# GNN attention kernel: one gathered tile in 64 is fetched by SyncE, row by row

### What does this kernel compute?

```python
h = jnp.maximum(_layernorm(x, axis=-1), 0.0)
h = (h @ W_node.T).reshape(num_nodes, H, HD)            # 4 heads of 32
e = (edge_attr_64 @ W_edge.T).reshape(num_edges, H, HD)
h_src = h[src]
h_tgt = h[tgt]
att = jnp.sum(jnp.concatenate([h_src, h_tgt, e], axis=-1) * a, axis=-1)
att = jnp.where(att > 0, att, 0.2 * att)
m = jnp.maximum(segment_max(att, tgt), 0.0)
ex = jnp.exp(att - m[tgt])
denom = segment_sum(ex, tgt) + (num_edges - deg)[:, None] * jnp.exp(-m)
h_prime = segment_sum((ex / denom[tgt])[:, :, None] * h_src, tgt)
return x + h_prime
```

### What does the change do?

In every second super from the fourth (number 3) on, the first tile of the last group is not gathered by GpSimd; these are 25 tiles. SyncE fetches that tile's 128 rows with 128 plain DMAs of 528 bytes, each from an address in a register. The row numbers come in as a new input, are multiplied by 528 once on VectorE and put into HBM; 128 byte offsets at a time are then brought to SBUF, and SyncE loads 16 of them into registers and issues 16 DMAs, four times in each super, beside the steps of the walk. One tile is so spread over two supers and is begun two supers ahead of its use. `landed` waits for the rows as well. The loads of the walk's bounds are made with a runtime check of their range.

```diff
@@ -67,6 +67,11 @@
+HAND_FIRST = 3
+HANDS = (SUPERS - HAND_FIRST + 1) // 2
+HAND_SLOT = GPS - 1
+HALF = P // 2
+ROW_BYTES = 4 * ROW
...
 
-def load(nc, e, numbers, largest):
+def load(nc, e, numbers, largest, checked=False):
 
     _, got = nc.values_load_multi_w_load_instructions(
         numbers, engines=[e.engine],
         skip_runtime_bounds_check_because="the tables are clamped to these bounds")
+    if checked:
+        return [nc.s_assert_within(v, 0, most) for v, most in zip(got, largest)]
     return [nc.s_assert_within(v, 0, most, skip_runtime_bounds_check_because="clamped tables")
             for v, most in zip(got, largest)]
...
 
 
 
-    lo, hi = pairs or load(nc, e, bounds[0:1, bass.ds(b, 2)], [PAIRS - 2, PAIRS])
+    lo, hi = pairs or load(nc, e, bounds[0:1, bass.ds(b, 2)], [PAIRS - 2, PAIRS], True)
     pair(lo, beside[0:2])
     pair(e.snap(lo + 1, min_val=1, max_val=PAIRS - 1), beside[2:4])
     third = e.snap(lo + 2, min_val=2, max_val=PAIRS)
...
 
 
-def build(nc, x, x_rows, src_l, dst_l, dst_groups, dst_first, dst_last, edges, w_node, w_edge, a, out):
+def build(nc, x, x_rows, src_l, hand, dst_l, dst_groups, dst_first, dst_last, edges, w_node, w_edge, a, out):
     table = nc.dram_tensor("h_table", (WINDOWS * P, ROW), F32, kind="Internal").ap()
+    table_bytes = table.rearrange("(o r) d -> o (r d)", o=1).bitcast(U8)
+    hand_at = nc.dram_tensor("hand_at", (HANDS, P), I32, kind="Internal").ap()
     terms = nc.dram_tensor("dst_terms", (GROUPS, TERMS, GROUP), BF16, kind="Internal").ap()
     place_terms = nc.dram_tensor("place_terms", (TERMS + 2, P), BF16, kind="Internal").ap()
     resets = nc.dram_tensor("resets", (GROUPS, HEADS, 2, GROUP), BF16, kind="Internal").ap()
...
+        hand_rows = sb("hand_rows", [HANDS, P], I32)
+        hand_offs = sb("hand_offs", [1, 2, P], I32)
         pe_rec = sb("pe_rec", [1, PAIRS + 1, 4], I32)
...
@@ -429,13 +444,33 @@
 
             def landed(b, i, q, last_turn):
 
-                n = LAST_LANDED if last_turn and q == RING - 1 else GPS * TILES
-                less = (EARLY - GPS) * TILES if q == 1 else 0
-                e.wait_ge(d_gath[q], i * (GPS * TILES * 16) + (n - less) * 16)
+                each = GPS * TILES - q % 2
+                n = LAST_LANDED - 1 if last_turn and q == RING - 1 else each
+                less = (EARLY - GPS) * TILES - 1 if q == 1 else 0
+                e.wait_ge(d_gath[q], i * (each * 16) + (n - less) * 16)
+                settle(e)
+                if q == RING - 1:
+                    e.wait_ge(d_hand[0], i * (P * 16) + P * 16)
+                if q == 1 and not (isinstance(i, int) and i == 0):
+                    e.wait_ge(d_hand[1], i * (P * 16))
                 e.sem_inc(gathered, 1)
                 if not last_turn:
                     e.dma_start(idx[:, q, :], src_l[:, bass.ds(b + RING, 1), :].rearrange(
                         "p o c -> p (o c)")).then_inc(d_idx[q], 16)
+
+            def hand_offsets(tile, which):
+
+                e.dma_start(hand_offs[:, which, :], hand_at[bass.ds(tile, 1), :]
+                            ).then_inc(d_hand_offs, 16)
+
+            def rows_by_hand(which, first, count):
+
+                offs = load(nc, e, hand_offs[0:1, which, first:first + count],
+                            [WINDOWS * P * ROW_BYTES - ROW_BYTES] * count)
+                slot = (RING - 1, 1)[which] * GPS + HAND_SLOT
+                for k, off in enumerate(offs):
+                    e.dma_start(gath[first + k:first + k + 1, slot, 0:ROW].bitcast(U8),
+                                table_bytes[:, bass.ds(off, ROW_BYTES)]).then_inc(d_hand[which], 16)
 
             def next_edges(b):
                 wait(e, e_mm, b * PAIR + PAIR)
@@ -472,10 +507,36 @@
             def feed(i, q, last_turn):
                 b = i * RING + q
                 final = last_turn and q == RING - 1
-                walk(nc, e, bounds, b - 1, pair,
-                     (None if final else lambda: next_terms(b, q), None,
-                      None if final else lambda: next_edges(b),
-                      lambda: landed(b, i, q, last_turn)))
+
+                def by_hand(k):
+                    if final:
+                        return
+                    tile = i * 2 + (-1, 0, 0, 1)[q]
+                    which = (1, 0, 0, 1)[q]
+                    if k == 0 and q % 2:
+                        wait(e, released, b + 2)
+                        settle(e)
+                        e.wait_ge(d_hand_offs, tile * 16 + 16)
+                        settle(e)
+                    if k == 0 and q % 2 == 0 and not (last_turn and q == RING - 2):
+                        hand_offsets(tile + 1, 1 - which)
+                    rows_by_hand(which, (1 - q % 2) * HALF + k * (HALF // 4), HALF // 4)
+
+                def step_0():
+                    if not final:
+                        next_terms(b, q)
+                    by_hand(0)
+
+                def step_2():
+                    if not final:
+                        next_edges(b)
+                    by_hand(2)
+
+                def step_3():
+                    landed(b, i, q, last_turn)
+                    by_hand(3)
+
+                walk(nc, e, bounds, b - 1, pair, (step_0, lambda: by_hand(1), step_2, step_3))
                 if not final:
                     next_resets(b)
 
@@ -485,7 +546,11 @@
             next_resets(0)
             wait(e, n_const, N_CONST + 1)
             e.sem_inc(d_out, 32)
+            wait(e, n_hand, 1)
+            e.dma_start(hand_at, hand_rows[:, :]).then_inc(d_hand_at, 16)
             e.wait_ge(d_fill, 16 * CHUNKS)
+            e.wait_ge(d_hand_at, 16)
+            hand_offsets(0, 0)
             for q in range(1, RING):
                 feed(0, q, False)
             with e.Fori(1, SUPERS // RING - 1) as i:
@@ -545,7 +610,9 @@
                         wait(e, s_b, ahead - LEAD)
                         settle(e)
                     last = last_turn and q == RING - 1 and g == GPS - 1
-                    for t in range(LAST_TILES if last else TILES):
+                    by_hand = g == HAND_SLOT and q % 2 == 1 and not (
+                        isinstance(i, int) and i == 0 and q == 1)
+                    for t in range(1 if by_hand else 0, LAST_TILES if last else TILES):
                         if t == TILES // 2 and not (isinstance(i, int) and i == 0):
                             wait(e, s_a, ahead - LEAD + 2)
                             settle(e)
...
@@ -790,6 +857,10 @@
                                          op=ALU.arith_shift_right))
             chain(e.memset(bounds[:, 0:1], 0))
 
+            e.wait_ge(d_hand_in, 16)
+            e.tensor_scalar(hand_rows[:, :], hand_rows[:, :], float(ROW_BYTES), None, ALU.mult
+                            ).then_inc(n_hand, 1)
+
             chain(e.memset(live[:, :], 0.0))
             for m in m_run:
                 chain(e.memset(m[:, :], 0.0))
...
     src_l = np.ascontiguousarray(
         src_pad.reshape(SUPERS, GPS * TILES, P).transpose(2, 0, 1))
+    hand = np.ascontiguousarray(
+        src_pad.reshape(SUPERS, GPS, TILES, P)[HAND_FIRST::2, HAND_SLOT, 0])
     dst_pad = np.full(total, WINDOWS * P - 1, np.int32)
     dst_pad[:N_EDGES] = dst
     follows = np.full((GROUPS, GROUP), -1, np.int32)
```

More of the change, by code:

```diff
@@ L267, in build @@
         d_early = sem("d_early")
+        d_hand_in, d_hand_at, d_hand_offs = (
+            sem(n) for n in ("d_hand_in", "d_hand_at", "d_hand_offs"))
+        d_hand = [sem(f"d_hand{i}") for i in range(2)]
         d_gath = [sem(f"d_gath{i}") for i in range(RING)]
@@ L272, in build @@
         n_const, = own_sems("Pool", "", "n_const")
-        (n_flags, n_bits, n_place, n_set, n_stat, n_cen, n_wt, n_var, n_rstd, n_s2, z_cols_done, scan_f,
+        (n_flags, n_bits, n_place, n_hand, n_set, n_stat, n_cen, n_wt, n_var, n_rstd, n_s2, z_cols_done, scan_f,
          scan_b, released) = own_sems(
-            "DVE", "", "n_flags n_bits n_place n_set n_stat n_cen n_wt n_var n_rstd n_s2 z_cols_done scan_f "
+            "DVE", "", "n_flags n_bits n_place n_hand n_set n_stat n_cen n_wt n_var n_rstd n_s2 z_cols_done scan_f "
             "scan_b released")
@@ L376, in _ @@
                 e.dma_start(idx[:, q, :], src_l[:, q, :]).then_inc(d_idx[q], 16)
+            e.dma_start(hand_rows[:, :], hand).then_inc(d_hand_in, 16)
             def store_rows(c, rows):
@@ L961, in load_end @@
             def load_end(b):
-                end, = load(nc, e, bounds[0:1, bass.ds(b + 1, 1)], [PAIRS])
+                end, = load(nc, e, bounds[0:1, bass.ds(b + 1, 1)], [PAIRS], True)
                 e.reg_mov(next_end, end)
@@ L1439 @@
     arrays = {
-        "x": x_pad, "x_rows": x_rows, "src": src_l, "dst": dst_l,
+        "x": x_pad, "x_rows": x_rows, "src": src_l, "hand": hand, "dst": dst_l,
         "dst_groups": dst_pad.reshape(GROUPS // 2, 2, GROUP),
```

### Where does the old version spend its time?

The page is one execution under the profiler, slowest core; times in us unless marked ns, Lnnn a source line. Parts: engine busy times, 40 slices in busy tenths (PEclk is TensorE's granted clock), DMA queues, the critical chain, the costliest instruction groups (busy, mean ns, idle before and its releaser), DMA issues.

```text
span 2135.9 us, 37087 instructions
## 1 busy us (share of the span) xinstructions
PE 1374.8 (64%) x8347; PEld 1130.8 (53%) x8348; DVE 1561.8 (73%) x4473; ACT 816.6 (38%) x2343; POOL 1582.3 (74%) x1672
## 2 busy tenths in 40 slices
PE   7456677667666566666666566666676575665676
PEld 6345565456555455555555455555455464554555
DVE  8779998676676676676776776776776776776777
ACT  7734445243243243343343343343343333333333
POOL 7777777777777777777777777777777777777771
PEclk9757776656656566656565666666556665565656
DMA  9943333333333333333333333333333333333331
GB/s 268 309 156 96 113 113 115 89 92 110 89 93 108 88 92 108 90 92 107 90 92 108 90 91 108 90 92 107 90 91 108 90 90 108 91 91 107 90 90 30
DMA packets 122508, 228.14 MB, mean 107 GB/s; under 512 B 41332, under 2 KB 81141, under 8 KB 115717
## 3 DMA queue, kind: packets, MB, share of 16 engines
q0 software_dynamic: 53152, 112.28, 20.9%
q1 hardware_dynamic: 67593, 113.48, 15.6%
q10 hardware_dynamic: 1732, 2.05, 0.3%
HBM read 182.00 MB, written 45.68 MB: 107 GB/s over the span
## 4 chain that ended last, share of the span: by engine, by line
POOL 69%; issue 23%; DVE 3%; DMA 1%; PE 1%; POOLq 1%; ACT 1%; SPq 1%; DVEq 0%; ACTq 0%
POOL gath L552 67%; POOL gath L524 2%; DMA resets<-ef 1%; SPq L416 1%; ACT gath L1092 0%; DVE vals L939 0%; POOLq L307 0%; POOLq L311 0%; PE bank_rn L1322 0%; DVE bank_rn L819 0%; DMA ef<-in_edges 0%; DVEq L85 0%; PE bank_p L1379 0%; DMA gath<-in_x_rows,idx 0%; DMA gath<-h_table,idx 0%
## 5 line engine op out<-in xcount | busy, mean ns | idle before, releaser
L552 POOL DMA_INDIRECT gath<-h_table,idx x1621 | 1533.7, 946 | 494.3 <-issue 493.1
L1197 ACT ACTIVATE ab<-ab_log 128x8 f32<-128x8 f32 x209 | 43.6, 208 | 1056.6 <-DVE ab_log L866 1056.6
L1379 PEld LDWEIGHTS bank_p<-vals,onehot 128*128 128x128 f32 x1664 | 377.8, 328 | 88.0 <-DVE vals L939 63.9
L1379 PE MATMUL bank_p<-vals,onehot 128*128 128x137 f32 x1664 | 407.6, 437 | 1.8 <-DVE vals L939 1.8
L1379 PEld LDWEIGHTS bank_w<-vals,onehot 128*128 128x128 f32 x1664 | 305.1, 271 | 98.7 <-DVE vals L939 61.1
L1379 PE MATMUL bank_w<-vals,onehot 128*128 128x137 f32 x1664 | 330.8, 374 | 26.4 <-DVE vals L939 26.3
L1330 PE MATMUL bank_rn<-ident,z_cols 128*16 128x128 f32 x416 | 94.0, 404 | 349.0 <-DVE z_cols L812 348.0
L812 DVE TENSOR_TENSOR z_cols<-bank_rn,gath 128x128 f32<-128x128 f32 x52 | 15.1, 290 | 378.4 <-SPq L435 378.4
L831 DVE SCALAR_TENSOR_TENSOR onehot_bits<-bank_w,tables,zz 128x1024 bf16 (+1 forms) x209 | 268.3, 1284 | 20.5 <-ACT zz L1148 1.2
L1355 PE MATMUL bank_s<-s_live,onehot_bits 128*128 128x24 bf16 x1672 | 80.2, 182 | 296.7 <-ACT onehot_bits L1219 273.1
L1330 PEld LDWEIGHTS bank_rn<-ident,z_cols 128*16 128x16 f32 x416 | 47.0, 123 | 387.3 <-DVE z_cols L812 363.3
(11 more groups left out here) (184 smaller groups left out, 1688.5 us busy)
## 6 DMA issues: line engine op xcount, KB each, us to landing
ef<-in_edges SPq DMA_DIRECT2D x52, 1024.0 KB, 5.3
out_x<-x_all SPq DMA_DIRECT2D x210, 128.0 KB
gath<-h_table,idx POOLq DMA_INDIRECT x1621
x_all<-in_x SPq DMA_DIRECT2D x14, 448.0 KB, 12.4
out_x<-x_all SPq DMA_DIRECT2D x14, 448.0 KB, 15.5
h_table<-gath SPq DMA_DIRECT2D x12, 462.0 KB
resets<-ef SPq DMA_DIRECT2D x8, 416.0 KB
flag_mem<-resets SPq DMA_DIRECT2D x52, 64.0 KB
```

Source lines behind the costliest of these rows:

```text
L552: e.indirect_dma_start(gath[:, q * GPS + g, t * ROW:(t + 1) * ROW], None, table, bass.IndirectOffsetOnAxis(idx[:, q, g * TILES + t:g * TIL ...
L1379: ins = e.matmul(half_p[q], onehot[q][:, t, :], vals[q][:, t, :], start=(t == 0), stop=(t == TILES - 1))
```

### What were the times without the change?

| | |
|---|---|
| time, median of 3 runs | 2139.05 us (2138.82 to 2139.35) |
| profiled execution, span from first to last instruction | 2135.9 us (no other time of this execution is given) |
| GpSimd busy | 1582.3 us, 74% of the span |
| VectorE busy | 1561.8 us, 73% |
| TensorE matmul busy, weight loads busy | 1374.8 us, 64%; 1130.8 us, 53% |
| ScalarE busy | 816.6 us, 38% |
| chain that ended last | GpSimd 69%, issue 23%, VectorE 3% |
| DMA queue of GpSimd's gathers, of SyncE's plain DMAs | 20.9%, 15.6% of 16 engines |

### Faster or slower?

The edit saved 0.94% of the run time.

The changed kernel took 2119.93 us (median of four runs, 2114.60 to 2121.37) against 2138.99 us for the kernel before on the same chip: a ratio of 0.9906, 95% interval [0.9893, 0.9918], so 19 us or 0.9% faster. The forecast was 2109 us. About 11 us of the forecast gain did not come.

The account below looks back on a forecast made before the run. The prediction took GpSimd's gathers to bound the kernel: 25 fewer at 1.25 us take 31.3 us off, start and tail unchanged, SyncE's added DMAs fitting under the beat, giving 2109 us. Range 2103 to 2250 us.

Parts of the forecast that it names:

- SyncE's beat: SyncE's time per super: 11.7 + 3 x 7.5 + about 2.6 = 36.8 us, under GpSimd's shortened 39.3, 2.5 us to spare.
- GpSimd's gathers cost 1.25 us each and set the end before: GpSimd bounds nearly the whole span; a gather costs 1.25 us, so 25 fewer take 31.3 us off its path.
- VectorE's stores come later without GpSimd noticing: With SyncE's 36.8 us fitting under the 39.3 us beat, later stores on VectorE would not delay GpSimd.
- three batches of 16 rows end to end: On SyncE, three of four batches per super lie end to end: 3 x 7.5 us, plus about 2.6 for stores and edges.
- A batch: Sixteen single-row DMAs on SyncE at 0.34 to 0.35 us each, with address load and per-row register work: about 7.5 us.
- the load of 16 addresses: Loading a batch's 16 addresses into SyncE's registers, estimated at 1 to 2 us.
- the stretch from the landing of a super's gathers to the next terms: On SyncE, 11.7 us, in which one batch hides before the fourth store.
- the fetching of the longer program: On SyncE, one of three possible causes of a row costing 0.60 us instead of 0.47; slower kernel given 0.34.
- The rival that was named: SyncE rows at 0.60 us instead of 0.47, batches of 9.6, beat near 44, about 2300 us; chance of slower 0.34.

### Why was the prediction right in direction and short in size?

**The main cause.** The change takes 25 gathers off GpSimd, the engine that set the end, and those are worth 28 us: with the tile filled by one plain DMA instead of 128 the kernel took 2110.69 us against 2138.69 before. Of these 28 us, 9 are lost because SyncE's queue takes GpSimd's place (2119.93 - 2110.69). The edges go through the kernel in 52 supers of 4096, and the beat of an engine is its time per super. When SyncE passes on the first super that is gathered from the table, GpSimd had ended its gathers 61 us (before) or 74 us (after) earlier. With the 64 single-row DMAs in each super SyncE's beat is 38.4 us, only 1.0 us shorter than GpSimd's 39.4, so it is still 18.7 us behind at super 47, and its queue has 54% of the chain that ended last. With one of every 16 single-row DMAs left out SyncE's beat fell to 37.4 us, it had caught up by super 32, and the kernel took 2113.47 us. With those same DMAs, but a load of addresses that takes 0.40 us longer in each batch of 16 rows, it took 2126.89 us.

**What held: GpSimd's gathers cost 1.25 us each and set the end before.** The beat of the kernel before was 39.95 us a super; with one gather in 64 left out it was 39.41 (with the tile filled by one DMA), 0.54 less where half of 1.25 is 0.62. Leaving out 25 brought 28.0 us, not 31.3.

**What failed: "VectorE's stores come later without GpSimd noticing".** The step compared two steady beats, forecast at 36.8 us for SyncE and 39.3 us for GpSimd, and took the longer one for the kernel's. It left out the state at the start: the gathers run far ahead of the walks over the edges, and the kernel before uses its 9 us of slack per super to make up that lag by super 8. A queue with 1 us of slack does not make up 74 us in 52 supers. GpSimd did notice, too: it waited 4.9 us for VectorE at 180 us and 1.7 us for TensorE at 186 us, where no wait of the gathers for an engine was over 0.3 us before, and its last gather came 21.5 us earlier instead of 31. From that gather to the end the changed kernel took 52.1 us (2119.5 - 2067.4) and the one before 47.0. That 2120 us still lies in the range owes something to the range, which was wide (2103 to 2250 us): the queue that was to have slack to spare set the end.

**What was mis-sized: SyncE's beat.** The forecast put three batches of 16 rows end to end, with their stores and the edges, at 25.1 us; they took 25.0 (from the end of the terms' DMA at 1064.52 to 1089.50). A batch was put at 7.5 us, with 1 to 2 us for the load of 16 addresses; the load took 1.16 us and the sixteen rows 5.3. The term that was off is the stretch from the landing of a super's gathers to the next terms, carried over as 11.7 us from the kernel before. From the landing to the end of the terms' DMA it took 12.4 to 12.8 us in three supers of four and 15.6 in the fourth, where the loop turns round (1010.71 to 1026.35): on average 1.6 us more, which is the difference between 36.8 and 38.4. About 0.7 us of it is the turn: from the loop's branch to the next instruction SyncE takes 2.8 to 3.4 us where it took 0.3 before, once in four supers. The forecast named the fetching of the longer program as a danger and put nothing for it in its sum. The checks of the walk's bounds that the change brought were at nothing in the sum as well. In the view of their line (count, ns min/median/max, first and last start in us):

```profile
L94 SPq FUSED_REGOPS  x104: 147/156/177, 144.3 to 2085.9; - x104
L94 SPq SEQ_ASSERT  x104: 18/18/37, 144.5 to 2086.1; - x104
```

Two of each per super are 0.35 us of SyncE's queue, 18 us in the kernel, and about 0.5 us a super with the gaps between them. The load of the bounds beside them took 651 ns where it took 470. Neither the checks nor the turn was taken out alone in a run; what each is worth of the 9 us is open.

**The lag and the size belong together.** With the forecast's own beat of 36.8 us SyncE would have gained 2.5 us a super, made up the 57.2 us that it was behind at super 8 by about super 30, and left the end to GpSimd. That is an estimate from these beats; the run with one DMA in 16 left out, at 37.4 us and level by super 32, bears it out.

**The rival that was named, and its size.** The prediction's way to a slower kernel was a row costing SyncE 0.60 us, a beat near 44 us (its own terms, 11.7 + 3 x 9.6 + 2.6, give 43.1) and 2300 us. A row took 0.33 us and 0.07 us of address load, so SyncE never became the longer of the two beats. It became the bound in the other way, by its lag.

**What does not explain the loss.** Contention in the DMA engines: GpSimd's beat was 39.4 us with the single-row DMAs and 39.4 us with one DMA in their place, so by this measure they do not slow the gathers. With GpSimd gathering every tile and SyncE fetching its rows all the same into a spare buffer the kernel took 2143.40 us, not the 2148 that 9 us on top would give. And when the gathers were made to start 11.3 us later, the changed kernel took 2121.65 us, 1.7 us more, so GpSimd's chain had about 10 us of room.

**What is open.** GpSimd is a little slower in all the changed kernels: 0.11 us a super with every tile gathered and the rows fetched aside (40.06 against 39.95 us), 0.09 with one DMA for the tile, where 39.32 was due. Some gathers take longer than the rest: 51 of 1118 in the latter, between 500 and 1900 us, are over 20 ns above the median of 944 ns, most of them by 20 to 120, against 3 of 1121 before. It makes 3 to 6 us in the kernel, comes with and without the single-row DMAs, and its cause was not found.

### What carries over to other kernels?

When work is moved from the engine that sets the end to one that has idle time, compare not only the two beats but the state at the start: a queue that begins 74 us behind needs its slack to catch up, and a slack of 1 us in 39 is not enough in 52 supers. The lag between what a producer has finished and what the consumer has passed on, taken at a few points of the kernel, shows this at once, while shares of busy time and averages of waits do not. A sum of beats also needs the control code that grows with the change: here the turn of a longer loop and two checks of bounds were most of what the forecast of SyncE's beat lacked. And in a queue of many small DMAs the loads of addresses and the register work count by the batch: here taking away one DMA helped only once the load beside it stayed as it was.

### What was not expected of the hardware?

- A DMA of one row of 528 bytes took SyncE 241 ns, against 320 to 380 (medians by kind) for the larger plain DMAs of its loop, and 29 ns to move its address; sixteen in a row took 5.3 us, 0.33 each. The lines of the changed kernel:

```profile
L472 SPq MOVE gath<-h_table x3200: 29/29/47, 147.1 to 2049.9; - x189
L472 SPq DMA_DIRECT2D gath<-h_table x3200: 237/241/322, 147.2 to 2050.0; - x189
```

- Loading 16 consecutive values into registers of SyncE took 1163 ns in one instruction, loading 15 took 1568. Loading two window numbers took 500 in the kernel before and 689 in the changed one (488 with one DMA for the tile); why it grew is open.
- From the loop's branch to the next instruction SyncE took 0.3 us while its instruction queue moved 0.18 or 0.19 MB in the whole kernel, and 2.8 to 3.4 us in the changed kernel, where it moved 1.01 MB.
- The spread of the runs was 2138.82 to 2139.35 us before, 2114.60 to 2121.37 after, 2109.93 to 2111.24 with one DMA for the tile. The first reset load came between 109.5 and 119.2 us in the profiles of the changed kernel and its variants. That a start of SyncE which varies makes the spread is not shown: with the gathers made to start 11.3 us later the runs took 2121.09 to 2122.01 us, though SyncE's lag lasted there too.
- The Trainium skill, "Perfetto Trace Analysis", section "What 'DMA-bound' means", names the issuing sequencer as a bound of its own, apart from the DMA engines. The trace agrees: SyncE's queue had 54% of the chain while the packets of the queue of plain DMAs took 16.4% of the 16 engines' time.
